# Sparsemax attention: the candidates of a row from 36 chunks of keys instead of 38

## The edit

The keys are cut into 36 chunks of 44 or 45 keys in place of 38 of 42 or 43, so a row has 288 candidates in place of 304. The number of keys that the first guess takes to lie above the threshold (USUAL_COUNT, in `start`) is 21 in place of 22. Nothing else is edited; all passes over candidates take their width from CHUNKS.

```diff
-CHUNKS = 38
+CHUNKS = 36
 RUNS = [(KEYS * c // CHUNKS, KEYS * (c + 1) // CHUNKS) for c in range(CHUNKS)]
 CAND = CHUNKS * 8
 FIRST, SECOND = 2, 4
-USUAL_COUNT = 22.0
+USUAL_COUNT = 21.0
 ROUNDS = 4
```

## The computation

```python
def sparsemax(x):
    x = x - jnp.max(x, axis=-1, keepdims=True)
    zs = -jnp.sort(-x, axis=-1)
    rho = jnp.arange(1, L + 1, dtype=x.dtype)
    cssv = jnp.cumsum(zs, axis=-1) - 1.0
    support = zs > cssv / rho
    k = jnp.maximum(jnp.sum(support, axis=-1, keepdims=True), 1)
    tau = jnp.take_along_axis(cssv, k - 1, axis=-1) / k.astype(x.dtype)
    return jnp.clip(x - tau, 0.0)
...
scores = jnp.einsum('bhqd,bhkd->bhqk', qh, kh) * scale
attn = sparsemax(scores)
out = jnp.einsum('bhqk,bhkd->bhqd', attn, vh)
...
x = x + jnp.tanh(g_xattn[0]) * xattn(layernorm(x), ctx_1024, ctx_1024, ...)
x = x + jnp.tanh(g_ffn[0]) * moe(layernorm(x), ...)
```

## The kernel as it stood

| | us |
|---|---|
| median of three runs | 7370.05 |
| the profiled execution's own time | 7368.65 |
| its span in the profile | 7367.0 |
| DVE (VectorE) busy, whole span | 6060.0 (82%) |
| ACT (ScalarE) busy, whole span | 5713.1 (78%) |
| PE (TensorE) busy, whole span | 5603.0 (76%) |
| POOL (GpSimd) busy, whole span | 2234.2 (30%) |
| DVE busy from 1,200 to 6,000 us | 4498.14 of 4800 |
| ACT busy from 1,200 to 6,000 us | 4510.26 of 4800 |

### Its profile

One profiled execution on the slowest core, in us unless ns is written; L12 is line 12 of the kernel. 1 busy time (PEld: TensorE's weight loads), 2 busy tenths in 40 slices (PEclk: granted clock), 3 DMA queues, 4 the chain that ended last, 5 costly groups with the idle time before them and its releaser, 6 DMA issues. The chain is left out here.

```text
span 7367.0 us, 165552 instructions
## 1 busy us (share of the span) xinstructions
PE 5603.0 (76%) x20864; PEld 1908.2 (26%) x20864; DVE 6060.0 (82%) x49979; ACT 5713.1 (78%) x12708; POOL 2234.2 (30%) x10037
## 2 busy tenths in 40 slices
PE   8976767767777777767777777677777775999999
PEld 5541111111111111111111111111111111666666
DVE  5559999999999999999999999999999995444443
ACT  2328999998999999989999999899999995222222
POOL 2223333333333333333333333333333332000000
PEclk9986776666677666666666766666676766999999
DMA  6651111111111111111111111111111112111110
GB/s 206 224 197 31 31 30 30 33 30 30 33 32 31 30 32 30 30 30 30 30 30 33 30 33 33 27 33 32 32 33 32 31 33 62 49 37 51 49 37 23
DMA packets 315562, 343.78 MB, mean 47 GB/s; under 512 B 113912, under 2 KB 238464, under 8 KB 314240
## 3 DMA queue, kind: packets, MB, share of 16 engines
q1 hardware_dynamic: 311936, 324.40, 15.7%
q0 software_dynamic: 2304, 8.39, 0.3%
HBM read 212.38 MB, written 120.10 MB: 45 GB/s over the span
## 5 line engine op out<-in xcount | busy, mean ns | idle before, releaser
L868 DVE MAX8 a_cand<-a_scores 128x8 f32<-128x42 f32 (+1 forms) x38912 | 4383.9, 195 | 295.3 <-issue 267.1
L591 PE MATMUL a_ring<-a_q,a_k 99*128 99x512 bf16 (+1 forms) x3328 | 1474.3, 555 | 800.5 <-ACT a_scores L656 513.8
L621 ACT ACTIVATE a_junk_act<-a_cand,a_ntau 128x304 f32<-128x304 f32 (+1 forms) x3840 | 1932.1, 519 | 150.2 <-DVE a_ntau L730 64.8
L536 PE MATMUL a_out<-a_attn,a_v 128*16 128x512 f32 (+1 forms) x6656 | 1428.5, 802 | 492.1 <-ACT a_attn L660 492.0
L656 ACT COPY a_scores<-a_ring 128x1024 f32<-128x1024 f32 (+1 forms) x2048 | 1609.0, 828 | 203.6 <-DVEq L822 104.4
L660 ACT ACTIVATE a_attn<-a_ring 128x1024 f32<-128x1024 f32 (+1 forms) x1792 | 1653.3, 975 | 1.9 <-PE a_ring L591 1.6
L587 PE MATMUL a_ring<-a_k,a_q 96*128 96x512 bf16 (+1 forms) x4096 | 1343.0, 455 | 90.9 <-DVE a_ident L681 32.9
L621 ACT ACTIVATION_READ_ACCUMULATOR a_junk_act<-a_cand,a_ntau 128x1 f32 x3840 | 785.2, 204 | 0.0
L587 PEld LDWEIGHTS a_ring<-a_k,a_q 96*128 96x128 bf16 x4096 | 384.7, 117 | 1473.0 <-ACT a_attn L660 690.7
L591 PEld LDWEIGHTS a_ring<-a_q,a_k 99*128 99x128 bf16 (+1 forms) x3328 | 287.3, 119 | 1635.9 <-ACT a_scores L656 893.5
L1206 ACT ACTIVATE e_hid<-e_hid_ps,e_b_in 128x512 f32<-128x512 f32 x256 | 173.1, 687 | 669.5 <-PE e_hid_ps L1153 669.2
(11 more groups left out here) (173 smaller groups left out, 5939.8 us busy)
## 6 DMA issues: line engine op xcount, KB each, us to landing
a_k<-k_parts SPq DMA_DIRECT2D x1536, 50.0 KB
k_parts<-p_ks SPq DMA_DIRECT2D x48, 800.5 KB, 7.4
o_parts<-a_o SPq DMA_DIRECT2D x1024, 32.0 KB, 1.6
e_o<-o_parts SPq DMA_DIRECT2D x64, 512.0 KB, 6.5
p_ctx<-in_ctx_t SPq DMA_DIRECT2D x16, 1601.0 KB, 8.5
v_heads<-p_v SPq DMA_DIRECT2D x16, 1536.0 KB
a_q<-q_parts SPq DMA_DIRECT2D x1536, 16.0 KB
a_v<-v_heads SPq DMA_DIRECT2D x256, 96.0 KB
```

Of the source, the lines that this page charges most:

```text
L536: mm = nc.tensor.matmul(out_ps[at:at + HEAD_DIM], v_st[0:rows, u, c], attn[0:rows, k, (c % 2) * BANK:(c % 2 + 1) * BANK], start=c < 4, sto ...
L591: mm = nc.tensor.matmul(at[0:rows, m * BANK:(m + 1) * BANK], k_st[0:SCORE_ROWS + TAU_ROWS, ut, c * P:c * P + rows], q_st[0:SCORE_ROWS + TA ...
L621: ins = nc.scalar.activation(into[:, t].rearrange("p (a b) -> p a b", b=CHUNKS), cand[:, u % SLOTS, t, 0:w], ACT.Relu, bias=ntau[:, u % 2, ...
L868: ins = V.max(cand[:, u % SLOTS, t, :, c], scores[:, u % SLOTS, t, lo:hi])
```

## Forecast, written ahead of the run

VectorE was taken to bound the attention stage, with ScalarE soon the limit. 105 us saved less 45 us for added checks gave 60 us faster, 7,310 us, with a range of 7,225 to 7,390.

## Measured

| | before | after |
|---|---|---|
| median, us | 7369.62 | 7438.74 |
| lowest to highest of four runs, us | 7367.32 to 7371.92 | 7435.05 to 7442.22 |
| span of the profiled execution, us | 7367.0 | 7433.4 |
| DVE busy, whole span, us | 6060.0 | 6053.7 |
| ACT busy, whole span, us | 5713.1 | 5674.7 |

A forecast was written before the change was run, and what follows sets the result against it.

The forecast's parts named there:

- VectorE saves 0.59 us a head by eight MAX8 fewer and shorter candidate passes: In each head on VectorE: eight MAX8 fewer save 0.50 us, shorter candidate passes 0.09 us; 150 us over 256 heads.
- ScalarE soon becomes the limit, 70% of 150 us is gained: ScalarE, busy 4,510 of 4,800 us, saves only 0.15 us a head itself, so 105 us of VectorE's saving counts.
- Marked tiles grow by 40%, 68 us at worst, 45 us after some have fallen into ScalarE's slack: Full checks on VectorE at 4.5 us each: 15 more in all cost 68 us at worst, 45 us counted.
- the power law as written: Growth of marked tiles: width ratio 44.5/42.1 to the eighth power with 36/38 as many chunks, some 40% by estimate.
- The way to a slower result that the prediction named: ScalarE already limits ordinary heads: 39 us gained, 60% more marked tiles lose 104 us, giving 7,435 us; slower 0.17.

## Afterwards

### Why the prediction was wrong

The cause of the slowdown is the full check of marked tiles: a tile whose threshold may be wrong is marked, and VectorE passes over all its 1601 keys again. The change did save time in the ordinary work, but its two halves each raised the checks (the wider chunks alone from 45 to 74, the lower count alone from 45 to 51, both to 78), and that cost more. With the loop over marked tiles never entered, the kernel takes 7132.5 us with 38 chunks and 7057.2 us with 36: 75 us saved. With the checks the same change costs 69 us. In parts, each a difference of two kernels' times:

| | us |
|---|---|
| shorter work, kernels without any check: 7132.5 to 7057.2 | -75 |
| tiles marked because a key may be missing, 35 to 57 of them: 192 to 299 us | +107 |
| tiles marked as far off before the last move, 6 to 12: 46 to 83 us | +37 |
| sum | +69 |

The measured difference is 7438.7 - 7369.6 = 69 us. (The sum has to come out, as its parts share their kernels; what the runs tell is how it divides. The two kernels with far-off marks alone ran once each, so the second and third lines may be off by a few us.) The prediction had 60 us faster, 105 us saved less 45 us for checks. Of the 129 us that it missed by, 30 us are in the saving and 98 us in the checks.

- *VectorE saves 0.59 us a head by eight MAX8 fewer and shorter candidate passes.* Right in the mechanism, and close in size: without checks VectorE's busy time fell by 0.51 us a head, and that of the MAX8 in the full kernels by 0.48 us, with 0.50 us forecast. The cost of a MAX8 is more in its being there than in its 42 or 45 keys. The Trainium skill ("Perfetto Trace Analysis", section "Optimizing Scalar/DVE Operations") gives about 60 ns of overhead for each VectorE instruction on SBUF, and says that the profiled latency is about twice this because half of it, the write acknowledgement, overlaps the next instruction. This trace agrees roughly: a MAX8 shows 195 ns in its row, but follows the one before after some 104 ns, of which an estimated 63 to 70 ns do not depend on the width (63 by the slope of another VectorE pass between 152 and 304 elements, 70 by the 105.6 and 107.6 ns of the MAX8 at 42.1 and 44.5 keys on average).
- *ScalarE soon becomes the limit, 70% of 150 us is gained.* The direction was right, the share too high: 75 us, half of it. Without checks ScalarE is busy 4485 of 4600 us of the attention with 38 chunks and 4513 with 36, and VectorE's wait for the slope from GpSimd, which waits for ScalarE's sums, grew from 12 to 125 us. The share is the poorer as VectorE had gained another 0.35 us a head that was not forecast, in idle time at the unentered loop.
- *Marked tiles grow by 40%, 68 us at worst, 45 us after some have fallen into ScalarE's slack.* This is the step that failed; the checks cost 143 us more (239 to 382 us). Three things in it were too small. The marks for missing keys grew by 63% (35 to 57), not 40%; the power law as written, (44.5/42.1) to the eighth times 36/38, gives 48% and not 40%, and why the marks grew beyond that was not tried. Chance may be part of it: such marks stand in 32 heads with 38 chunks and 51 with 36, and only 18 of these are the same. A tile marked for a missing key costs 5.2 to 5.5 us, its few steps with it, not 4.5 us: VectorE needs about 2 us of register reads and branches around a check, of which only the 0.9 us ahead of it had been read from the trace. And slack took up little: VectorE works through a check while no MAX8 runs, a head that holds one check took 25.63 us against 20.55 us, and of the 411 us that the heads with checks took longer, 382 us were gone when the checks were left out.
- *The usual count* (the number of keys that the first guess takes to lie above the threshold) *had no term in the sum.* That failed too: it was put at nothing without a reason. The count of 21 in place of 22 cost 35 us with 36 chunks and 38 us with 38, about half of the slowdown, as changing it alone showed; the width alone, at an unchanged count, cost 32 us (7371.4 to 7403.6 us). The count acts at least in part through the marks for rows whose threshold is still far off before the last move. Counted by head, these far-off marks are 6 with 38 chunks and the count of 22, 10 with the count of 21, and 9 and 12 with 36 chunks, so the count brings three or four and the width two or three. With 38 chunks the heads with checks explain all 38 us of the count; with 36 they explain 14 of the 35 us, and the rest stays open.

The way to a slower result that the prediction named, marked tiles up by 60% at only a small gain, gave 7,435 us and came within 4 us of the time. That was luck in the sizes: its terms were 39 us gained and 104 us lost, where 75 and 143 us were measured.

### What to carry to other kernels

Where a kernel saves work by a shortcut with a costly fallback, count how often the fallback runs and price one from the timeline, from the last instruction ahead of it to the first behind, including the register reads and branches; here 28 more marked tiles of 1024 (41 to 69) outweighed a saving in each of 256 heads. How often it runs has to be counted on the data, not scaled: here a forecast of 40% more stood against 63%. A constant that is "adapted" along with a size is a change of its own, to be timed alone: here both 38 chunks and 36 were faster with the old count of 22 than with 21.

### What the runs showed of the hardware

- A branch on data costs VectorE even when the loop behind it is not entered: 0.73 us idle in most heads with 38 chunks and 0.38 us with 36, in kernels that differ in the number of MAX8 around it and not in the branch; over some 226 heads without checks all "issue" idle before the MAX8 was 183 and 96 us. The trace places the difference behind the compare-and-branch that leaves the loop: VectorE's queue starts its next instruction 0.53 us after that branch with 38 chunks and 0.20 us after it with 36 (medians of 256 heads, with the checks and without), while the register read ahead takes 0.31 us in both. Why the step behind the branch is shorter with 36 chunks was not tried. Where the loop is entered once, the idle time is 0.80 us ahead of the pass and 1.21 us behind the last small operation (kernel after).
- A check's small operations behind the pass, on single columns or rows, nearly all waiting for the one before, took from 3030.68 to 3032.63, 1.95 us, as long as the pass over 1601 keys (1.89 us) that they follow.
